# Moving the work around a first attention, and fp32 weighted sums in a second

## The diff under test

First attention: the three scales are made at step 5 instead of after step 7, and the product that sums them moves from step 7 to step 4. All six sums of absolute values run on ACT ahead of the first exponentials, between the stacked queries. POOL multiplies the raw weights before it splits WQ, not after; WV and WA are split later, and WV is loaded later. On DVE the division of group 4 (`attended(4)`) goes ahead of the first rounding, that of group 7 behind the last. Second attention: the transposed weights are copied once per key block, as fp32 (blocks 0 and 2 on DVE, 1 and 3 on ACT), no low halves are made of them or of the values, and the weighted sum is one fp32 product instead of three bf16 ones. Half of the divisions go to DVE, all four for the first head. The last head's weighted sums go ahead of the output projection of the head before it. Four warm-up products are added at the end of the first feed-forward block, and POOL splits the last three of the eight pieces of WO later.

```diff
-SPLIT_ORDER = "WKC WVC WK WV WQ WA WO WG".split()
+SPLIT_ORDER = "WKC WVC WK WQ WA WV WO WG".split()
...
-                load_weights(p, sp, "WVC WK WV WQ")
+                load_weights(p, sp, "WVC WK WQ")
...
-                load_weights(p, sp, "WA WO WG")
+                load_weights(p, sp, "WV WA WO WG")
...
-                split_weights(p, g, "WKC WVC WK WV WQ")
+                split_weights(p, g, "WKC WVC WK")
                 g.wait_ge(s_inv, 1)
...
-                split_weights(p, g, "WA")
+                split_weights(p, g, "WQ")
...
-                for i in range(1, HALF):
+                for i, sums in ((1, (0,)), (2, (1, 2)), (3, (3, 4, 5))):
                     stacked("q", i)
-                for n in range(3):
-                    absolute(n // KD, n % KD)
+                    for n in sums:
+                        absolute(n // KD, n % KD)
...
                     maximum(s, 0)
+                    if s == 5:
+                        weight_scales()
...
-                weight_scales()
                 attended(3)
...
+                attended(4)
                 rounded(*half_set(0), 2)
-                attended(4)
+                attended(5)
                 rounded(*half_set(1), 4)
-                attended(5)
                 attended(6)
-                attended(7)
                 tern.wait()
                 tern.add(v.tensor_scalar(p.W12[:, :, :], p.W12[:, :, :], -1.0, None, ALU.max))
+                attended(7)
...
-                    if s == 7:
-                        pe.wait_ge(s_ao, 3)
+                    if s == HALF:
+                        pe.wait_ge(s_aq, 5)
...
+                keep_warm(p, pe, G[0][:, 0:512], 4)
...
-                for t in range(TB):
-                    g.wait_ge(p.ctx_sems["vout"], t + 1)
-                    split_in_place(g, p.V[:, t, :, :]).then_inc(p.ctx_sems["vlo"], 1)
-                split_weights(p, g, "WO")
+                split_weights(p, g, "WV")
+                split_weights(p, g, "WO", slice(0, 5))
...
+                def copied(u, k):
                     i = NKT * u + k
                     act.wait_ge(s_kT, i + 1)
                     if i >= 4:
                         act.wait_ge(s_pv, i - 3)
+                    act.activation(shown(PTs[:, i % 4, :], k), shown(turned(u, k)[:, :], k), ACT.Copy).then_inc(s_pa, 1)
...
+                def divide(u, h):
+                    v.wait_ge(s_sum, 2 * u + h // 2 + 1)
+                    v.tensor_scalar(E[:, u % 2, h, :], E[:, u % 2, h, :], rs[:, u % 2, h:h + 1], None, ALU.mult).then_inc(s_dv, 1)
...
-                    for i, (x, y) in enumerate(TERMS):
-                        mm = pe.matmul(dst, half(p.V[:, k, u * HD1:(u + 1) * HD1, :], y), four(PTs[:, (NKT * u + k) % 4, x, :])[:, h:h + n, own],
-                                       start=(k == 0 and i == 0), stop=(k == NKT - 1 and i == 2))
-                    return mm
+                    return pe.matmul(dst, words_f32(p.V[:, k, u * HD1:(u + 1) * HD1, :]), four(PTs[:, (NKT * u + k) % 4, :])[:, h:h + n, own],
+                                     start=(k == 0), stop=(k == NKT - 1))
...
-                output(KV1 - 2)
+                pe.wait_ge(s_olo, KV1 - 1)
                 pe.wait_ge(s_e, H1)
-                pe.wait_ge(s_plo, NKT * KV1)
+                pe.wait_ge(s_pd, 2 * KV1)
+                pe.wait_ge(s_pa, 2 * KV1)
                 for s in range(2):
                     for k in range(NKT):
                         mm = weigh(KV1 - 1, k, last(s), 2 * s, 2)
                     mm.then_inc(s_pv, 1)
+                output(KV1 - 2)
```

More of the change, by code:

```diff
@@ L445, in _ @@
                         stacked("k", g + 2)
-                    elif g < 5:
-                        absolute((g + 1) // KD, (g + 1) % KD)
                     if g == G0 - 2:
@@ L516, in weight_scales @@
                 def weight_scales():
-                    v.wait_ge(s_t, 4)
+                    v.wait_ge(s_t, 1)
                     tern.link(v.tensor_reduce(p.mean[:, :], bank[7][:, S:S + 6].rearrange("p (m k) -> p m k", m=3), AX.X, ALU.add))
@@ L800, in _ @@
             def _(g):
+                g.wait_ge(s_hqT, 1)
+                split_weights(p, g, "WA")
                 for i in range(2):
@@ L1036, in second_attention @@
         E = sb("E", [P, 2, REP1, NKT * P])
-        PTs = T.rearrange("p a b n -> p (a b n)").bitcast(BF16).rearrange("p (b x n) -> p b x n", b=4, x=2)
+        PTs = T.rearrange("p a b n -> p (a b) n")
         OT = room.rearrange("p a n -> p (a n)").bitcast(BF16).rearrange("p (w h n) -> p w h n", w=2, h=H1)
[L1039 to L1042, removed]
+        (s_var, s_sd, s_xn, s_dch, s_tr, s_hhi, s_hlo, s_tab, s_kp, s_ksq, s_kms, s_krms, s_kinv, s_krep, s_krot, s_kt, s_ktlo, s_v, s_vout,
+         s_qp, s_qsq, s_qss, s_qrms, s_rq, s_qt, s_qtlo, s_xq, s_late, s_s, s_nb, s_e, s_sum, s_en, s_dv, s_kT, s_pa, s_pd, s_pv, s_ohi, s_olo, s_y) = \
+            p.sems(c, "var6 sd6 xn6 dch6 tr6 hhi6 hlo6 tab6 kp6 ksq6 kms6 krms6 kinv6 krep6 krot6 kt6 ktlo6 v6 vout6 "
+                      "qp6 qsq6 qss6 qrms6 rq6 qt6 qtlo6 xq6 late6 s6 nb6 e6 sum6 en6 dv6 kT6 pa6 pd6 pv6 ohi6 olo6 y6")
         UPD = [(x, w, k) for x, w in TERMS for k in range(KD)]
@@ L1094, in _ @@
                 turn_queries(3)
+                split_weights(p, g, "WO", slice(5, None))
                 split_weights(p, g, "WG")
@@ L1137, in divide @@
                     act.activation(E[:, u % 2, h, :], E[:, u % 2, h, :], ACT.Copy, scale=rs[:, u % 2, h:h + 1]).then_inc(s_en, 1)
-                def high(u, k):
+                def copied(u, k):
                     i = NKT * u + k
@@ L1143, in high @@
                         act.wait_ge(s_pv, i - 3)
-                    act.activation(shown(PTs[:, i % 4, 0, :], k), shown(turned(u, k)[:, :], k), ACT.Copy).then_inc(s_phi, 1)
+                    act.activation(shown(PTs[:, i % 4, :], k), shown(turned(u, k)[:, :], k), ACT.Copy).then_inc(s_pa, 1)
                 for h in range(REP1):
                     exps(0, h)
-                for h in range(REP1):
-                    divide(0, h)
                 for t in range(TB):
@@ L1161, in _ @@
                         turned_out(u - 1, 0, REP1, bank[6][:, :])
-                    high(u, 0)
-                    high(u, 1)
+                    copied(u, 1)
                     if u + 1 < KV1:
-                        divide(u + 1, 0)
-                        divide(u + 1, 1)
                         exps(u + 1, 2)
                         exps(u + 1, 3)
-                    high(u, 3)
+                    copied(u, 3)
                     if u + 1 < KV1:
@@ L1243, in high @@
                         v.wait_ge(s_pv, i - 3)
[L1244 to L1257, removed]
+                    v.tensor_copy(PTs[:, i % 4, :], turned(u, k)[:, :]).then_inc(s_pd, 1)
                 def attended(u, h, n, src, done):
@@ L1270, in _ @@
                     shift(0, i)
[L1271 to L1274, removed]
+                for i in range(2):
+                    inverse(0, i)
+                    divide(0, 2 * i)
+                    divide(0, 2 * i + 1)
                 peak(1, 0)
@@ L1280, in _ @@
                         attended(u - 1, 0, REP1, bank[6][:, :], u)
-                    low(u, 0)
-                    if u + 1 < KV1:
-                        inverse(u + 1, 0)
+                    copied(u, 0)
                     if u + 1 < KV1:
@@ L1287, in _ @@
                         shift(u + 1, 1)
-                    low(u, 1)
-                    high(u, 2)
-                    low(u, 2)
+                        inverse(u + 1, 0)
+                        divide(u + 1, 0)
+                        divide(u + 1, 1)
+                    copied(u, 2)
                     if u + 1 < KV1:
                         inverse(u + 1, 1)
-                    low(u, 3)
                     if u + 2 < KV1:
@@ L1375, in spread @@
                     if k == 0:
-                        pe.wait_ge(s_en, REP1 * (u + 1))
+                        pe.wait_ge(s_dv, REP1 + 2 * u)
+                        if u >= 1:
+                            pe.wait_ge(s_en, 2 * u)
                     if i >= 2 and (u < KV1 - 1 or k < 2):
-                        pe.wait_ge(s_plo, i - 1)
+                        pe.wait_ge((s_pd, s_pa)[k % 2], 2 * u + k // 2)
                     for h in range(REP1):
@@ L1393, in product @@
                         pe.wait_ge(s_olo, u)
-                    pe.wait_ge(s_plo, NKT * u + k + 1)
+                    pe.wait_ge((s_pd, s_pa)[k % 2], 2 * u + k // 2 + 1)
                     if u == 0 and k == 0:
-                        pe.wait_ge(p.ctx_sems["vlo"], TB)
-                        pe.wait_ge(s_vlo, TB)
+                        pe.wait_ge(p.ctx_sems["vout"], TB)
+                        pe.wait_ge(s_vout, TB)
                     weigh(u, k, bank[6][:, :], 0, REP1).then_inc(s_pv, 1)
```

## The program it belongs to

```python
# layer 0: 32 heads of 8 in 8 groups, then a block with ternary weights
scores = einsum('bnghd,bmgd->bnghm', q, k) / sqrt(8)      # causal and padding mask
out = einsum('bnghm,bmgd->bnghd', softmax(scores), v) @ w_o.T + b_o
wq = clip(round(w * scale), -1, 1) / scale                # scale = 1 / mean(abs(w))
h = silu(x @ w1q.T) * (x @ w2q.T);  x = x + h @ w3q.T
# layer 1: 16 heads of 128, 4 key/value heads, 256 context keys and 256 own keys
scores = einsum('blhd,bmhd->bhlm', q, k_full) / sqrt(128) + mask
probs = softmax(scores)
out = einsum('bhlm,bmhd->blhd', probs, v_full)            # the weighted sums
x = x + out.reshape(B, L, 2048) @ wo
# then a block of routed experts
```

## Where the time went without the edit

| | |
|---|---|
| median of 3 runs | 206.35 us (205.96 to 206.99) |
| the profiled execution, its own time | 206.16 us |
| span of its slowest core, core 4 | 204.0 us |
| spans of all cores | 196.1 to 204.0 us |
| PE busy | 174.6 us (86%) |
| DVE busy | 133.0 us (65%) |
| ACT busy | 105.6 us (52%) |
| POOL busy | 104.8 us (51%) |

### One profiled run, no edit

One profiled execution on the slowest core, in us unless ns is written; L12 is line 12 of the kernel. 1 busy time (PEld: TensorE's weight loads), 2 busy tenths in 40 slices (PEclk: granted clock), 3 DMA queues, 4 the chain that ended last, 5 costly groups with the idle time before them and its releaser, 6 DMA issues. The chain is left out here.

```text
span 204.0 us, 3768 instructions; the slowest of 8 cores (196.1 to 204.0 us)
## 1 busy us (share of the span) xinstructions
PE 174.6 (86%) x1412; PEld 124.0 (61%) x1420; DVE 133.0 (65%) x312; ACT 105.6 (52%) x217; POOL 104.8 (51%) x137
## 2 busy tenths in 40 slices
PE   7799999991687885999999388798877999999994
PEld 2377666650446543499945144474764989888872
DVE  7757778851578597559972565948526672857663
ACT  2583996853037305335488567868444554322320
POOL 8929409299970004299689999999404000000000
PEclk9999999999589699799999969999999999999999
DMA  5699589999930000899980000000000000000000
GB/s 128 142 257 268 93 225 320 275 295 292 325 140 0 3 0 0 188 264 288 320 285 24 0 0 0 3 2 0 0 3 0 0 3 0 3 2 3 0 0 26
DMA packets 13061, 21.32 MB, mean 104 GB/s; under 512 B 1907, under 2 KB 8948, under 8 KB 12788
## 3 DMA queue, kind: packets, MB, share of 16 engines
q1 hardware_dynamic: 11814, 20.20, 34.2%
q10 hardware_dynamic: 942, 0.79, 1.6%
q0 software_dynamic: 288, 0.10, 0.4%
HBM read 20.85 MB, written 0.33 MB: 104 GB/s over the span
## 5 line engine op out<-in xcount | busy, mean ns | idle before, releaser
L1731 PE MATMUL d<-zm,WB 128*128 128x256 bf16 x168 | 19.3, 272 | 0.3 <-DVE zm L1607 0.3
L920 POOL TENSOR_TENSOR kv_room<-kv_room 128x512 bf16<-128x512 f32 x6 | 6.6, 1120 | 24.9 <-DVE kv_room L1000 18.0
L502 DVE TENSOR_REDUCE NM<-pair 128x2 bf16<-128x512 f32 (+1 forms) x24 | 16.1, 688 | 4.5 <-PE pair L644 2.1
L1387 PE MATMUL c<-ropeT,kv_room 128*128 128x512 bf16 (+2 forms) x60 | 11.7, 328 | 8.1 <-DVE ropeT L1252 8.1
L1731 PEld LDWEIGHTS d<-zm,WB 128*128 128x128 bf16 x168 | 16.3, 98 | 2.3 <-issue 0.5
L1132 ACT ACTIVATE E<-c,bias,rq 128x512 f32<-128x512 f32 x16 | 12.3, 773 | 5.4 <-DVE bias L1233 5.1
L920 POOL TENSOR_TENSOR WB<-WB 128x448 bf16<-128x448 f32 x16 | 14.3, 939 | 0.0
L443 ACT ACTIVATE PT<-pair 128x512 f32<-128x512 f32 x24 | 12.6, 606 | 3.1 <-PE pair L665 3.1
L79 ACT ACT_TABLE_LOAD x9 | 11.5, 1283 | 3.1 <-issue 2.9
L1370 PE MATMUL c<-kv_room,QT 128*128 128x512 bf16 x44 | 12.5, 397 | 0.4
L1387 PEld LDWEIGHTS c<-ropeT,kv_room 128*128 128x128 bf16 x60 | 5.2, 99 | 12.3 <-DVE ropeT L1252 7.0
(11 more groups left out here) (295 smaller groups left out, 466.2 us busy)
## 6 DMA issues: line engine op xcount, KB each, us to landing
WB<-WB_in SPq DMA_DIRECT2D x1, 3584.0 KB, 16.7
WQ<-WQ_in SPq DMA_DIRECT2D x1, 2048.0 KB, 15.5
WO<-WO_in SPq DMA_DIRECT2D x1, 2048.0 KB, 17.9
WG<-WG_in SPq DMA_DIRECT2D x1, 1792.0 KB, 22.2
WDA<-WDA_in SPq DMA_DIRECT2D x1, 1792.0 KB, 24.9
raw<-w12T_in SPq DMA_DIRECT2D x1, 1408.0 KB, 8.0
WA<-WA_in SPq DMA_DIRECT2D x1, 1024.0 KB, 11.9
WD<-WD_in SPq DMA_DIRECT2D x1, 896.0 KB, 20.2
```

Source lines behind the costliest of these rows:

```text
L502: v.tensor_reduce(out, src, AX.X, ALU.max, negate=True).then_inc(s_fa, 1)
L920: return g.tensor_tensor(half(words, 1), words_f32(words), half(words, 0), ALU.subtract)
L1387: mm = pe.matmul(dst, half(p.V[:, k, u * HD1:(u + 1) * HD1, :], y), four(PTs[:, (NKT * u + k) % 4, x, :])[:, h:h + n, own], start=(k == 0 ...
L1731: mm = pe.matmul(lora(m, w), half(p.WB[:, w, t, m * P:(m + 1) * P, :], x), zm[:, y, w, t, :], start=(i == 0), stop=(i == 3 * ET1 - 1))
```

## Timing with the edit

Faster: a run takes 5.1% less time than it did.

The changed kernel takes 0.949 of the time of the kernel before (95% interval 0.937 to 0.961), about 195.6 us against 206.16 us, where 195.7 us was forecast. Three of its first four timings (217.14, 214.78 and 197.64 us) fell in a slower state of the chip, in which whole groups of cores run at a lower clock; the ratio compares undisturbed runs alone (194.53, 194.56 and 197.35 us), and the plain median of the four, 206.21 us, is of no use here.

The account below looks back on a forecast made before the run. TensorE was taken as bound by waits for a chain on other engines; minus 5.7 us in the first attention and minus 5.0 us in the second sum to minus 10.7 us, 195.7 us, 8 in 10 between 192.3 and 199.5 us.

Parts of the forecast that it names:

- 5.7 us from the first attention: First attention: 5.7 us from the wait and 1.0 us from the clock, less 1.0 us for sums: minus 5.7 us.
- 5.0 us from the second: Second attention: about 7.5 us of waits and half a microsecond gained, less 3 us for fp32 products: minus 5.0 us.
- The stall and the clock: End of first attention: TensorE's wait for group 4's division goes, 5.7 us, and the half clock after it mostly, 1.0 us.
- The sums of absolute values: First attention: three more sums before the first exponentials, partly hidden by gaps between the stacked queries, cost 1.0 us.
- The waits ahead of the weighted sums: Second attention: of 8.1 us idle for low halves, about 7.5 us goes through no low halves, single copies and shared divisions.
- The fp32 products: Second attention's weighted sums: about 0.2 us more TensorE time a block, 3 us in all, all on the path.
- The half microsecond from the new order of the last head: Second attention, last head: the new order takes half a microsecond more off the waits.
- the later pieces of WO: Second attention: the pieces of WO that GpSimd splits later are not awaited; no time was charged for them.
- The shared divisions: Second attention: named with the missing low halves and single copies as reasons for about 7.5 us less waiting.
- The strongest way to the other side: First attention's wait moves to divisions 5 to 7, scores' chain still paces the second; 210.4 us; slower given 0.02.

## Afterwards

### Why the prediction was right, and where its steps missed

The forecast was 195.7 us, made of 5.7 us from the first attention and 5.0 us from the second; 0.949 of the time before, about 195.6 us, was measured. The first attention's part alone gave 0.967, 6.9 us, and the second's alone 0.977, 4.8 us. The direction and the two mechanisms held. That the total came within 0.1 us is luck: several terms were off to either side and cancelled, and the three undisturbed timings of the changed kernel themselves lie between 194.5 and 197.4 us.

**Main cause, the first attention.** The largest share comes from the end of the first attention, 14.75 us on the slowest core before and 8.13 us after. Two things held it there, and both hang on GpSimd's list. GpSimd waited until 40.67 us for the load of WQ, split WQ for 8.03 us, only then multiplied the raw ternary weights, then split WA until 60.07 us. TensorE stood for 5.69 us for a division that VectorE had put behind a rounding of those weights; and the stage could not end before GpSimd had. On this core VectorE ended last and GpSimd close before it, so that taking away the stall alone could give only about 1 us (an estimate: GpSimd's end at 60.07 us and half a microsecond behind it, against the next stage's start at 61.65). Timelines of the kernel before, core 4:

```profile
55.38 4.69 POOL L920 TENSOR_TENSOR WA<-WA 128x512 bf16<-128x512 f32 x4
...
60.90 0.43 DVE L560 BATCH_NORM_STATS2 ln_stats<-X 128x6 f32<-128x256 f32 x1
...
61.65 1.47 PE L951 MATMUL pair<-CTS,WKC 128*128 128x256 bf16 x12 [1.23 <-PEq L280]
```

The change sends the multiplication ahead of WQ and the splitting of WV and WA out of the stage, so that GpSimd is through at 47.78 us.

**The forecast saw the first hold and not the second.** It said that with the scales made early and the multiplication ahead of WQ the wait goes, and that was so. It did not say that the stage also ends with GpSimd's last instruction. With only the divisions moved ahead of the roundings, TensorE's stall disappeared and the kernel took 1.009 of the time before: TensorE finished at 53.0 us and waited for 8.59 us, until half a microsecond after GpSimd's end at 61.04 us. With the splitting of WA taken out of the stage as well, the next stage began 3.9 us sooner and the ratio was 0.987. From there to the 0.967 of the whole first part lie the early scales and the multiplication ahead of WQ, which were not run by themselves. Even the fastest core of the kernel before, core 0, which had no long stall, was held in this way: VectorE was done at 55.45 us, GpSimd at 55.89 us, and the next stage began at 56.43 us. The cores differ in when WQ lands (36.53 us on core 0, 40.67 us on core 4), and the time is that of the slowest core, which is why a stall that two of eight cores hardly had (1.68 us on core 0, 0.69 us on core 7) was worth the whole 6.6 us.

**The stall and the clock, forecast at 5.7 and 1.0 us.** At the end of the first attention the clock came back: 0.77 before, 1.00 after. TensorE's busy time in that stretch fell from 7.67 to 5.95 us, 1.7 us and not 1.0, and its idle time from 7.08 to 2.18 us, 4.9 us and not 5.7; the two together, 6.6 us, are close to the 6.7 forecast. The forecast left out that the clock can fall later. In the changed kernel core 1 had 0.91 in the feed-forward block, which took 19.60 us there and 18.10 us on core 3 (54.65 to 72.75), where the clock was 1.00. These 1.5 us are most of the 1.8 us by which the spans of the two cores differ.

**The sums of absolute values, charged with 1.0 us, cost nothing.** This term was wrong. All six now stand before the first exponentials, and these began at 22.69 us, against 22.70 us before: the gaps between the stacked queries hid all of them.

**The second attention, forecast at minus 5.0 us,** gave 3.9 us in the traces' loop over the heads and 4.8 us when timed alone. The mechanism was right and the terms were off. The waits ahead of the weighted sums fell from 8.1 to 3.1 us, 5.0 us and not 7.5. The fp32 products cost 2.6 us more of TensorE against 3 forecast. The half microsecond from the new order of the last head was a loss: with the projection of the third head put back ahead of the last weighted sums, the path from the last transposes to the output took 8.13 us instead of 9.01. The waits gave less than forecast, the tail cost more, and yet 3.9 us came: full clock in the loop (1.00 instead of 0.96) made up for part of it, as TensorE's busy time there rose by only 1.2 us (32.98 to 34.20). The four extra warm-up products ahead of this attention were not run by themselves. From the end of the feed-forward block to the loop it took 28.99 us with them and 29.93 us without, on one core each where that block had run at a low clock, so they may have given up to 0.9 us; where it had run at full clock it took 29.02 and 28.78 us.

**Where the second attention's gain stopped.** The forecast said that the later pieces of WO are not awaited. TensorE does not wait for them, but the stage waits for the list that they lengthen. GpSimd is busy for 38.00 of the loop's 38.41 us, ends at 141.68 us, and the next stage starts at 142.03 us. The output is copied by 141.40 us, only 0.28 us sooner, so the two ends had become almost equal. This is why the shorter tail, with the third head's projection back in its place, bought nothing: the next stage still came 10.07 us after the last transposes, against 10.06 us. And it is why the loop gets shorter when GpSimd's list does: with all divisions on ScalarE the list lost 1.07 us and the loop took 37.3 to 37.4 us on seven of the eight cores.

**The shared divisions, counted among the reasons for the shorter waits, were none.** With all 16 divisions back on ScalarE the kernel took 0.941 (0.933 to 0.948) of the time before. On VectorE they took 1.05 us each instead of 0.715 us, and for the first head they put the second head's maxima back, so that ScalarE waited for 3.91 us. What carries the second attention's gain is then the rest of its part, probably that a block needs one copy and no low half; no run has that alone, and so this step is argued and not shown.

**The strongest way to the other side,** that the wait would move from the division of group 4 to those of groups 5 to 7, did not happen: TensorE waits for 0.24 to 0.33 us for them on core 1. Nor did the second attention keep its old length. The wait can move, but to the end of the stage, as the run with only the divisions moved shows.

### What to carry to other kernels

Where all engines enter a stage together, read for each of them when its list for the stage before ends, the idle and the background ones too: the last one sets the start, and removing a stall on the busiest engine then only moves the wait to the end of the stage. Work that a background engine does for a later stage has a price as soon as its busy time comes near the length of the stage, as GpSimd's 38.00 of 38.41 us here: 1.07 us off its list were 1.07 us off the stage. On several cores a stall is worth what it costs on the slowest one, so look at how the cores differ before giving a size to it.

### What the runs showed of the hardware

One rounding on VectorE took 0.88 us when GpSimd was idle and 4.02 us when it was splitting WQ. Timeline of VectorE, changed kernel, core 1:

```profile
44.51 4.02 DVE L544 TENSOR_SCALAR W<-raw 128x1408 bf16<-128x1408 f32 x1
...
48.82 0.88 DVE L544 TENSOR_SCALAR W<-raw 128x1408 bf16<-128x1408 f32 x1
```

It ended at 48.53 us, 0.75 us after GpSimd's last piece of WQ (47.78 us), so it looks as if it had stood still through three pieces of about 1.0 us each and then run. On core 0 the same instruction took 2.67 us and again ended 0.75 us after GpSimd (47.38 and 46.63 us), and so it was on all eight cores. The Trainium skill, "SBUF — State Buffer", section "SBUF: two separate sides", says that VectorE, in its two-port modes or with two SBUF inputs, and GpSimd contend for one pair of ports, "not a bandwidth split" but an exclusive lock that whichever starts first holds for its whole instruction. These two rows agree with a lock, in that the rounding ended the same 0.75 us behind GpSimd, however long it had been under way. That it waits through several of GpSimd's instructions and not only the one under way is what the rows here show, but it is not always so: in the run with the first attention's part alone, on core 1, the rounding took 1.24 us in the midst of the splitting, and the piece of GpSimd's that began meanwhile took 1.69 us instead of 1.04. The divisions on VectorE, 0.59 to 1.49 us for one and the same form while GpSimd was splitting, fit the same picture, and GpSimd lost by them in turn: 15.03 us for WB with them, 14.31 without.

The granted clock fell after long waits of TensorE and stayed low for a while into the next stage. With only the divisions moved, it was 1.00 up to the wait of 8.59 us and 0.73 from 62 to 82 us, and the feed-forward block took 22.15 us where a core at 1.00 took 18.10. It also fell without a long wait: with the first attention's part alone no wait of TensorE from 46.9 to 62 us was longer than 1.3 us on cores 0 and 1, and the clock of the one was 0.75 from 54 to 62 us, that of the other 1.00. What decides between the two, these runs do not show.
